# Softmax with ScalarE's exponentials and sums per head, probabilities divided ahead of their transposes, and values as the standing operand

**Trace summary.** The page is one execution under the profiler, slowest core; times in us unless marked ns, Lnnn a source line. Parts: engine busy times, 40 slices in busy tenths (PEclk is TensorE's granted clock), DMA queues, the critical chain, the costliest instruction groups (busy, mean ns, idle before and its releaser), DMA issues.

```text
span 796.4 us, 20698 instructions
## 1 busy us (share of the span) xinstructions
PE 742.8 (93%) x6770; PEld 691.7 (87%) x6770; DVE 618.8 (78%) x1645; ACT 471.6 (59%) x998; POOL 375.1 (47%) x390
## 2 busy tenths in 40 slices
PE   5678999999999999999999999998998878999986
PEld 4568999999999999999999999997877777999984
DVE  2255878888888888888888888889988648888875
ACT  3444556666566656666655656565543456899960
POOL 3642243666564655655565646554362455122200
PEclk9887999999999999999999999999999968999996
DMA  5421123331221111222111221102124012122205
GB/s 184 140 67 51 40 80 101 127 103 51 57 65 53 49 49 49 53 58 59 49 49 50 68 53 51 50 11 71 33 75 170 19 45 67 51 66 63 62 22 154
DMA packets 44269, 53.97 MB, mean 68 GB/s; under 512 B 13651, under 2 KB 31251, under 8 KB 43696
## 3 DMA queue, kind: packets, MB, share of 16 engines
q1 hardware_dynamic: 30048, 38.84, 16.9%
q0 software_dynamic: 12544, 12.87, 5.8%
q10 hardware_dynamic: 1616, 1.48, 0.6%
HBM read 42.69 MB, written 10.26 MB: 66 GB/s over the span
## 4 chain that ended last, share of the span: by engine, by line
PE 75%; DVE 12%; ACT 4%; issue 3%; DMA 2%; POOL 2%; DVEq 1%; ACTq 0%; SPq 0%
PE psTP L452 10%; PE psSO L590 9%; PE psTP L453 8%; PE psTP L454 8%; PE psSO L672 7%; PE psSO L612 6%; PE psSO L538 4%; PE psTP L524 3%; PE psTP L557 3%; PE psSO L710 3%; PE psTP L710 3%; DMA x_raw<-in_x 2%; PE psTP L635 2%; PE psSO L607 2%; DVE qkv L975 2%
## 5 line engine op out<-in xcount | busy, mean ns | idle before, releaser
L1329 POOL DMA_INDIRECT expert_rows<-hn,slot x128 | 167.6, 1309 | 66.6 <-DVE slot L1177 34.3
L1262 POOL TENSOR_TENSOR x_lo<-x_raw,x_hi 128x752 fp32r<-128x752 f32 x64 | 114.9, 1796 | 142.6 <-ACT x_hi L780 142.6
L975 DVE SCALAR_TENSOR_TENSOR qkv<-psTP,taps,qkv 128x368 f32<-128x368 f32 x192 | 113.9, 593 | 74.6 <-ACT qkv L788 73.2
L788 ACT ACTIVATE qkv<-psTP,taps 128x372 f32<-128x372 f32 x192 | 108.8, 567 | 89.0 <-PE psTP L454 88.7
L978 DVE SCALAR_TENSOR_TENSOR qkv<-psTP,taps,qkv 128x364 f32<-128x364 f32 x192 | 114.6, 597 | 6.8
L452 PE MATMUL psTP<-x_hi,wtok_hi 128*128 128x376 f32 x256 | 94.5, 369 | 13.7 <-DVE wtok_lo L963 9.0
L590 PEld LDWEIGHTS psSO<-vrow,probT 93*93 93x93 f32 x1024 | 94.6, 164 | 4.5 <-ACT probT L830 3.5
L590 PE MATMUL psSO<-vrow,probT 93*93 93x65 f32 x1024 | 95.0, 247 | 1.8 <-DVE resid L1110 0.8
L453 PE MATMUL psTP<-x_lo,wtok_hi 128*128 128x376 f32 x256 | 88.1, 344 | 0.0
L454 PE MATMUL psTP<-x_hi,wtok_lo 128*128 128x376 f32 x256 | 87.8, 343 | 0.0
L452 PE MATMUL psTP<-xnT_hi,wqkv_hi 128*128 128x372 f32 x192 | 77.8, 405 | 9.1 <-DVE qkv L978 5.0
(11 more groups left out here) (193 smaller groups left out, 1577.3 us busy)
## 6 DMA issues: line engine op xcount, KB each, us to landing
x_raw<-in_x SPq DMA_DIRECT2D x64, 376.0 KB, 3.2
w1s<-in_w POOLq DMA_DIRECT2D x8, 512.0 KB, 4.8
w<-in_w SPq DMA_DIRECT2D x4, 1024.0 KB, 6.9
out<-resid SPq DMA_DIRECT2D x16, 160.0 KB, 2.5
xsE<-expert_rows SPq DMA_DIRECT2D x36, 64.0 KB, 2.1
xs<-expert_rows SPq DMA_DIRECT2D x36, 64.0 KB, 1.8
xs<-expert_rows POOLq DMA_DIRECT2D x36, 64.0 KB, 2.1
expert_rows<-hn,slot POOLq DMA_INDIRECT x128, 3.5
```

What stands on the lines that cost most here:

```text
L788: nc.scalar.activation(qkv[u][:, k, :, :], psP[(k + 1) % 2][:, 0:GT].rearrange("p (b n) -> p b n", n=NT), ACT.Copy, scale=taps[:, k, 2:3]) ...
L975: nc.vector.scalar_tensor_tensor(dst[:, :, 1:NT], src[:, :, 0:NT - 1], taps[:, k, 1:2], dst[:, :, 1:NT], ALU.mult, ALU.add).then_inc(tap1_ ...
L1262: nc.gpsimd.tensor_tensor(x_lo[u][:, 0:PIECE], x_raw[u][:, :], x_hi[u][:, 0:PIECE].bitcast(F32), ALU.subtract)\
L1329: nc.gpsimd.indirect_dma_start(rows, bass.IndirectOffsetOnAxis(slot[1 - u][:, c:c + 1], 0), hn[1 - u][:, c % GB, :], None)\
```

**Timings so far.**

| | before |
|---|---|
| time, median of 3 runs | 794.22 us |
| profiled execution | 798.25 us |
| its span in the trace | 796.4 us |
| PE / PE weight loads busy | 93% / 87% |
| DVE / ACT / POOL busy | 78% / 59% / 47% |

**Computes.**

```python
# tokens: h (64, 93, 128)
xn = layernorm(layernorm(h)) * gamma + beta
q, k, v = (conv3(xn @ w1.T, wd) for each of q, k, v)        # 512 channels, 3 taps along the sequence
sim = q @ k.T / 8 + alibi, masked above the diagonal        # per sequence and head, 93 x 93
attn = softmax(sim)
h = h + (attn @ v, heads side by side) @ wout.T
...                                                        # gate, top 2 of 16 experts, silu, mean, mix
```

**Patch.** The bias table and the scale of the queries change sign, so that the scores arrive negated, and the row maximum becomes a minimum. ScalarE now takes the exponentials straight from the scores, one instruction per head with the row's minimum as bias and the sum of the row as second output: eight per slot. VectorE inverts the sums and multiplies the 93x744 probabilities by them; TensorE transposes these, and ScalarE copies them out of PSUM with two plain copies. In the product of probabilities and values the values now stand as weights (93x64 per head) and the transposed probabilities stream past (93 columns); the two heads of a pair write to partitions 0 to 63 and 64 to 127. That output is already transposed, so the four transposes of the attention output and VectorE's pass over 93x512 are gone. The scores open the slot, and the work of all four engines is put in a new order. The diff, cut to its core (what is left out is the sign of the constants, renamed semaphores, and moves of GpSimd's and the last steps' work):

```diff
-        rmax = sb("rmax", [NT, 2, 4])
-        shifted = sb("shifted", [NT, 2, 4, NT])
+        vrow = [sb(f"vrow{u}", [NT, H, DH]) for u in range(2)]
+        rmin = sb("rmin", [NT, 2, 4])
+        prob = sb("prob", [NT, 2, 4, NT])
         probT = sb("probT", [NT, 2, 4, NT])
         rden = sb("rden", [NT, 2, 4])
-        attn = sb("attn", [NT, H * DH])
         attnT = sb("attnT", [128, QB, NT])
         stat2 = sb("stat2", [NT, GB, 6])
         mv2 = sb("mv2", [NT, GB, 2])
@@ -195,8 +194,9 @@
         psS, psO = psSO[:, 0:2, :], psSO[:, 2:4, :]
...
         psRT = psV[:, 384:384 + NT]
+        psPT = [psO[:NT, 0, 0:GT], psV[:NT, 0:GT]]
         psHn = psO[:, 1, 0:GT]
         psGate = psO[:NT, 1, 384:448]
         psRank = psO[:NT, 1, 448:512]
@@ -216,9 +216,8 @@
         wtok_hi_done, wtok_lo_done, wqkv_hi_done, wqkv_lo_done, pads_ready = (
...
+            def scores(t, u, s, n):
+                if s == 0:
+                    wait(pe, conv_done, (t - 3) * NBLK + 2 * QB)
+                    if isinstance(t, int) and t == 3:
+                        pe.wait_ge(bias_cast, 4)
+                        pe.wait_ge(attn_w_in, 16 * 4)
+                wait(pe, exp_done, n * 2)
+                wait(pe, rden_done, n)
+                for a in range(2):
+                    nc.tensor.matmul(psS[:NT, a, 0:4 * NT], ident16[:NT, :NT], bias[:, a, :],
+                                     start=True, stop=False, skip_group_check=True)
+                for hh in range(4):
+                    for a in range(2):
+                        lo = 64 * a
+                        mm = nc.tensor.matmul(psS[:NT, a, hh * NT:(hh + 1) * NT],
+                                              qkv[1 - u][lo:lo + 64, hh, s, :], qkv[1 - u][lo:lo + 64, QB + hh, s, :],
+                                              start=False, stop=True, skip_group_check=True)
+                mm.then_inc(s_mm, 1)
+            def turn_prob(t, f, s, n):
+                pe.wait_ge(prob_ready, n)
+                wait(pe, res_add, n - 1)
+                pe.wait_ge(v_evac, n)
+                if f.scat and s == 1:
+                    wait(pe, rwT_evac, t - 4)
+                for a in range(2):
+                    for hh in range(4):
+                        mm = nc.tensor.transpose(psPT[a][:, hh * NT:(hh + 1) * NT], prob[:, a, hh, :], ident[:NT, :NT])
+                    mm.then_inc(p_tr, 1)
+            def turn_values(t, u, f, s, n):
+                if s == 0:
+                    pe.wait_ge(conv_done, (t - 2) * NBLK)
+                wait(pe, p_evac, n * 2)
+                for j in range(QB):
+                    mm = nc.tensor.transpose(psV[:NT, j * 128:(j + 1) * 128],
+                                             qkv[1 - u][:, 2 * QB + j, s, :], ident[:, :])
+                mm.then_inc(v_tr, 1)
+            def weigh(s, n):
+                pe.wait_ge(p_evac, n * 2)
+                pe.wait_ge(v_evac, n)
+                for hh in range(4):
+                    for a in range(2):
+                        mm = nc.tensor.matmul(psO[64 * a:64 * a + 64, 0, hh * NT:(hh + 1) * NT],
+                                              vrow[(s + 1) % 2][:, 2 * hh + a, :], probT[:, a, hh, :],
+                                              start=True, stop=True)
+                mm.then_inc(pv_mm, 1)
...
+                    if f.attn:
+                        scores(t, u, s, n)
                     if prev:
-                        pe.wait_ge(shift_done, n)
-                        for a in range(2):
-                            for hh in range(4):
-                                mm = nc.tensor.transpose(psS[:NT, a, hh * NT:(hh + 1) * NT], shifted[:, a, hh, :],
-                                                         ident[:NT, :NT])
-                            mm.then_inc(p_tr, 1)
...
+                    if f.norm and s == 3:
+                        wait(pe, xn_ready, t)
+                        wait(pe, conv_done, (t - 2) * NBLK + 9)
                         for b in range(GB):
...
+                            mm = nc.tensor.transpose(psP[1][:, b * NT:(b + 1) * NT], xn[:, b, :], ident[:NT, :NT])
+                        mm.then_inc(xnT_tr, 1)
...
+                    if f.proj:
+                        proj(t, u, f, 3 * s)
+                    if f.gate and s == 2:
+                        wait(pe, hn_ready, t - 3)
+                        wait(pe, base_done, t - 4)
+                        for b in range(GB):
+                            mm = nc.tensor.transpose(psHn[:, b * NT:(b + 1) * NT], hn[u][:, b, :],
+                                                     ident[:NT, :NT])
+                        mm.then_inc(hnT_tr, 1)
...
                     if f.tok:
                         tok_taps(t, s, 0, 1)
+                    if prev:
+                        weigh(s, n)
                     if q is not None and s == 0:
                         turn_quad(q)
...
-                    if prev:
-                        pe.wait_ge(p_evac, n * 2)
-                        pe.wait_ge(v_evac, n)
-                        wait(pe, norm_done, n - 1)
...
-                        for h in range(H):
-                            mm = nc.tensor.matmul(psO[:NT, h // 4, (h % 4) * (DH + 1):(h % 4 + 1) * (DH + 1)],
-                                                  probT[:, h % 2, h // 2, :], vrow[(s + 1) % 2][:, h, :],
-                                                  start=True, stop=True)
-                        mm.then_inc(pv_mm, 1)
...
-                    if f.attn:
...
-                        wait(pe, p_evac, n * 2)
-                        for a in range(2):
-                            nc.tensor.matmul(psS[:NT, a, 0:4 * NT], ident16[:NT, :NT], bias[:, a, :],
-                                             start=True, stop=False, skip_group_check=True)
-                        for hh in range(4):
-                            for a in range(2):
-                                lo = 64 * a
-                                mm = nc.tensor.matmul(psS[:NT, a, hh * NT:(hh + 1) * NT],
-                                                      qkv[1 - u][lo:lo + 64, hh, s, :], qkv[1 - u][lo:lo + 64, QB + hh, s, :],
-                                                      start=False, stop=True, skip_group_check=True)
-                        mm.then_inc(s_mm, 1)
...
                     if f.proj:
                         proj(t, u, f, 3 * s + 1)
+                    if f.attn:
+                        turn_values(t, u, f, s, n)
                     if f.tok:
-                        tok_taps(t, s, 1, 2)
-                    if f.attn and prev:
-                        pe.wait_ge(v_evac, n + 1)
-                    if f.scat and s == 0:
-                        wait(pe, rw_done, t - 4)
-                        wait(pe, a_evac, n - 1 if prev else B)
-                        mm = nc.tensor.transpose(psRT, rw[:, :, :].rearrange("p b e -> p (b e)"),
-                                                 ident[:NT, :NT])
-                        if not prev:
...
-                    if prev:
-                        pe.wait_ge(norm_done, n)
-                        for j in range(QB):
-                            mm = nc.tensor.transpose(psV[:, j * NT:(j + 1) * NT], attn[:, j * 128:(j + 1) * 128],
-                                                     ident[:NT, :NT])
-                        mm.then_inc(a_tr, 1)
...
                     if f.tok:
-                        tok_taps(t, s, 3, 1)
+                        tok_taps(t, s, 2, 1)
                     if f.proj:
                         proj(t, u, f, 3 * s + 2)
                     if prev:
                         pe.wait_ge(a_evac, n)
-                        if f.gate and s == 3:
-                            wait(pe, base_done, t - 3)
                         for j in range(QB):
                             mm = nc.tensor.matmul(psWout, attnT[:, j, :], wout[:, j, :],
                                                   start=(j == 0), stop=(j == QB - 1))
                         mm.then_inc(out_mm, 1)
...
+                    if f.tok:
+                        tok_taps(t, s, 3, 1)
+                    if f.gate and s == 2:
+                        wait(pe, hnT_evac, t - 3)
+                        for b in range(GB):
+                            mm = nc.tensor.matmul(psGate[:, b * E:(b + 1) * E], hnT[:, b * NT:(b + 1) * NT],
+                                                  wgate[:, :], start=True, stop=True)
+                        mm.then_inc(gate_mm, 1)
+                        if q is not None:
+                            up_quad(q, 0, 2)
+                    if f.scat and s == 0:
+                        wait(pe, rw_done, t - 4)
+                        wait(pe, v_evac, n + 1 if f.attn else B)
+                        nc.tensor.transpose(psRT, rw[:, :, :].rearrange("p b e -> p (b e)"),
+                                            ident[:NT, :NT]).then_inc(rwT_tr, 1)
...
+            def exponentials(a):
+                for hh in range(4):
```

(159 more changed lines are left out.)

81 lines of the change are left out of this document (19 added, 62 removed).

**Effect.** Run time stayed within half a per cent, down by 0.39%.

| | before | after |
|---|---|---|
| median of 16 runs | 795.21 us (793.25 to 797.76) | 792.67 us (789.81 to 794.48) |
| ratio, 95% interval | | 0.9961 (0.9948 to 0.9974) |
| profiled execution / its span | 798.25 / 796.4 us | 791.94 / 790.3 us |
| PE, DVE, ACT busy | 742.8, 618.8, 471.6 us | 706.6, 605.4, 607.5 us |

The two profiled executions lie 6.1 us apart in span, more than the medians do. TensorE's busy time fell by 36 us, so its waits grew by about 30 us.

A forecast was written before the change was run, and what follows sets the result against it. TensorE was taken to set the pace: its 9.09 us slot would fall to 8.30 to 8.77 us, about 8.8 us with ScalarE's waits. Over 64 slots 19 us less gave 775 us, range 742 to 812 us.

The forecast's parts named there:

- TensorE's saving: Per slot on TensorE, four attention-output transposes go, 0.32 us, and the probabilities-values product loses 0 to 0.47 us if pairs overlap.
- VectorE's part: In each slot VectorE trades one 93x744 pass for another and loses the 0.69 us pass over 93x512.
- ScalarE's part: Per slot, eight exponentials of 93x93 at 0.35 us, 2.8 us in all, raise ScalarE's work from 5.59 to 8.4 us.
- the rival in which each exponential occupies ScalarE for 0.45 us: ScalarE has 9.2 us per slot; with waits slot about 9.4 us, about 814 us; slower by over 0.5% had chance 0.25.
- ScalarE's place in the loop: ScalarE goes in order; its exponentials release reciprocal, next scores and multiplication, so some waits return on TensorE; no separate size.
- The slot: Slot of the loop falls from 9.09 to about 8.8 us, 0.3 us less, 19 us over 64 slots.

**Why the prediction was wrong in its size, and what it had right.**

775 us were forecast, with two chances in three for a gain of over 0.5%; 792.67 us were measured, 0.4% under the kernel before, in the band within 0.5% that had been given a chance of 0.09. The range of 742 to 812 us holds that time, but seven eighths of the forecast gain didn't come.

**The main cause.** The new sequence did shorten TensorE's work, by 2.82 us per step of four slots, and 3.36 us per step came back as waits, so a full step went from 36.59 to 37.13 us. Two things make these waits, and they overlap. The larger is VectorE waiting for GpSimd: passes of VectorE that have both operands in SBUF do not end until GpSimd's subtraction of 128x752 numbers is over. With that subtraction cut to 8 columns and a power of about the same duration put in its place, the changed kernel took 760.57 us in place of 792.67, at 34.34 us per step, 2.79 us less; the same replacement in the kernel before moved it from 795.52 to 793.87 us only. The other is the eight short exponentials. With two long ones in their place, which leave out the row minimum and the sums, and GpSimd's subtraction as it was, the kernel took 751.87 us at 34.96 us per step, 2.17 us less, although VectorE's passes waited as long as before. With both replacements the step was 33.77 us, the chain of waits was TensorE alone, and the kernel took 737.28 us. So of the 3.36 us per step 1.19 are won only by the replaced subtraction, 0.57 only by the long exponentials, and 1.60 by either.

**TensorE's saving: right.** The forecast was 0.32 us per slot for the transposes and up to 0.47 for the product, if the heads of a pair overlap: 0.32 to 0.79 us. The product measured 0.80 us after 1.30, and the saving was 2.82/4 = 0.70 us. Overlooked were 0.17 us by which the transposes of the probabilities, now to two banks, got longer.

**VectorE's part: the step that failed.** The prediction had VectorE "trade one pass of 93x744 for another" and lose the pass over 93x512, so no wait was put down for it. The old pass subtracted the maximum from scores in PSUM and took 0.93 us in all 64 slots, with GpSimd busy or not. The new one multiplies two SBUF operands and takes up to 1.94 us under the subtraction. And the new order moved two small old passes, 0.26 and 0.14 us long, under the subtraction, where they take 2.7 and 0.8 us. VectorE's busy share was taken as the measure of its part, and the forecast did not ask what GpSimd does at the moments to which the passes move. With the subtraction out of the way in the first slot of each step alone the kernel took 778.77 us and the step 35.79 us, so the small pass there is worth 1.34 us per step, and the two in the third slot the other 1.45 us of the 2.79.

**ScalarE's part: right in kind, its work put too high.** The estimate was 0.35 us per exponential and 8.4 us of work per slot. One is 0.353 us long, but the next begins after 0.27 us, with its sum read out meanwhile, and the slot has 50.42/60 x 37.13/4 = 7.80 us of ScalarE work. So the rival in which each exponential occupies ScalarE for 0.45 us did not come; that its slot of 9.4 us is nearer to the measured one than the forecast is chance. The Trainium skill (ScalarE: Activation LUTs, section "What ACT_TABLE_LOAD costs") has an overlap of about 93 ns between activations in a row; the 0.353 - 0.27 = 0.08 us here come near it, with the read of the sum in between. That ScalarE's place in the loop brings waits back on TensorE was forecast and came true: 13.8 us of what the long exponentials won alone came in the last fifteen slots.

**The slot.** 8.8 us were forecast, from 9.09; by the distances of the reductions it was 36.59/4 = 9.15 us before and is 37.13/4 = 9.28 us. TensorE's own work in it is 33.77/4 = 8.44 us, inside the 8.30 to 8.77 us of the forecast. So the forecast held 8.8 - 8.44 = 0.36 us of waits per slot, and 3.36/4 = 0.84 us came: the waits are the term that was put too low. By the slot alone the kernel would have become slower.

**The start: not in the prediction.** The first row reduction comes 10.95 us earlier, and without that there would be no gain at all: the profiled executions lie only 6.10 us apart. That the kernel came out faster was luck as far as the prediction goes. In the kernel before, TensorE waited 3.30 us for a convolution pass up to 59.51 us and had a granted clock of 0.50 from 60 to 65 us; after the change it is 1.00 there. Moving only ScalarE's normalisation to the end of the slot, in the kernel before, brought 5.43 us of the lead and cost 1.04 us in every full step, 799.83 us in all. The rest of the lead was not taken apart.

**What to carry to other kernels.**

When a pass on VectorE moves its operands from PSUM to SBUF, or moves in time, look in the timeline at what GpSimd does at that moment: a pass of four columns, 0.14 us by itself, took 0.8 us when GpSimd's 1.8 us subtraction in SBUF was on. A reordered loop should be judged by the length of its full step and by its start separately, for a gain of 11 us at the start hid a step that was 0.54 us longer. And a saving on the busiest engine is only worth what the loop through the others leaves: here both the waits and the exponentials had to go before TensorE's 2.82 us per step were all there. Two causes in one loop should be removed alone and together, since 2.79 and 2.17 us won singly were 3.36 us won together.

**What the runs showed of the hardware.**

- In the changed kernel VectorE's passes with two SBUF operands that overlapped GpSimd's subtraction ended 0.02 to 0.79 us after it, in all 32 cases of three passes (93x4, 93x128, 93x744). A pass with one SBUF operand, 93x4, did so twice in sixteen, with 2.81 and 0.23 us in place of 0.15. Under GpSimd's power of 93x6, and in most cases under its indirect DMAs, they kept their own durations.
- A pass that began during an indirect DMA with the subtraction next on GpSimd waited for both: 2.69 to 2.76 us in nine of the sixteen steps. Where no subtraction followed it took 0.26 us, and with the power next in place of the subtraction, from a like moment of the indirect DMA, 0.25 to 0.29 us. Why it does not get through before the subtraction begins stays open.
- It also works the other way: with the power in place, the 8-column subtraction that followed the start of VectorE's multiplication took 0.54 us where its mean is 0.30. Both in the timeline of that run:

```profile
320.06 0.93 DVE L1097 TENSOR_TENSOR prob<-prob,rden 93x744 f32<-93x744 f32 x1
...
320.51 0.54 POOL L1265 TENSOR_TENSOR x_lo<-x_raw,x_hi 128x8 fp32r<-128x8 f32 x1
```

- With standing weights of 93x64 and two heads that write to partitions 0 to 63 and 64 to 127 in turn, sixteen passes of 93 columns took 0.80 us, against 1.30 us for sixteen of 65 columns with weights of 93x93 and one set of output partitions. That fits an overlap of the pairs; no run separates it from the narrower weights.
